# An attention, memory-bank and expert kernel: the second half's scores in one run, the bias on ScalarE, the last mixing in fp32, the first half's spread inputs on GpSimd

## What was changed

Seven pieces, all behind the attention:

- second half of the bank: the second half is turned earlier, its four score blocks stand in one run on TensorE, without the router's matmuls between them; ScalarE loads no other function table between the two halves, and the split of expert 1's weights stands ahead of the turned copy;
- the first half's router: its exponential is a power on GpSimd, and GpSimd makes the spread inputs; comparing and counting are done in halves, between other work of VectorE;
- VectorE's low parts of the normalised tokens go to GpSimd, and one of VectorE's pairs of gathered copies to ScalarE;
- the gates of the slots (`slot_probs`) are computed ahead of the first expert's second part;
- the bias is scaled on ScalarE, expert by expert, not by GpSimd in one run of eight;
- the mixing waits for the high and the low part each by itself;
- the last expert's result has a PSUM bank of its own and is mixed in fp32, without the split, each half of the tokens released by itself.

```diff
@@ buffers
+        def result_ps(e):
+            return (bank(0, 0) if e == E - 1 else bank(1, 1))[0:AS, 0:D]
+        ownT_last = region_t[0:AS, 2816:2816 + TOK]
@@ GpSimd
             split_first(0)
-            n = 2
-            for j, kind in ((0, "bank"), (1, "ln"), (0, "ln"), (1, "bank"), (1, "ln")):
...
-            pool.wait_ge(b2_in, 16)
-            pool.wait_ge(slot_ok, 1)
-            for e in range(E):
-                pool.tensor_scalar(b2_bc[:, e, :], b2_bc[:, e, :], slot_prob[:, e:e + 1], None, ALU.mult).then_inc(b2_scaled, 1)
-            for e in range(E):
+            bank_power(0, 3)
+            split_first(1, [0])
...
+            power()
+            pool.wait_ge(normed, 2 * NJ)
+            split_first(1, [1])
+            bank_power(1, 5)
...
+            power()
+            pool.wait_ge(larg_ok, 1)
+            pool.tensor_tensor(lexp[:, 0, :], euler[:, 0:1].to_broadcast([P, E]), larg[:, :], ALU.pow).then_inc(lexp_pool, 1)
+            pool.wait_ge(prob_ok, 1)
+            for dst, row, done in ((spread_in[0], own_column, spread_pool), (own_bound[0], tie_factor, bound_pool)):
+                for h in range(2):
+                    es = slice(h * EH, (h + 1) * EH)
+                    pool.tensor_tensor(dst[:, es], per_expert(prob[:, 0, es]), per_token(row[:, :]), ALU.mult).then_inc(done, 1)
...
+            def tokens_lo(j):
+                pool.wait_ge(xn_hi, j + 1)
+                pool.tensor_tensor(xn_split[:, 1, j, :], xn[:, j, :], xn_split[:, 0, j, :], ALU.subtract).then_inc(xn_lo, 1)
+            tokens_lo(0)
...
+            tokens_lo(1)
+            for e in range(E - 1):
                 pool.wait_ge(y_hi, e + 1)
@@ TensorE
             def expert_down(e):
...
-                if e:
+                if e == E - 1:
+                    pe.wait_ge(hid_in, 2 * (E - 1))
+                elif e:
                     pe.wait_ge(y_ok, e)
-                else:
-                    pe.wait_ge(slot_read, 1)
                 for m in range(HC):
-                    mm = pe.matmul(bank(1, 1)[0:AS, 0:D], h_act[:, e % 2, m, :], w2_sb[e % RING][:, m, :],
+                    mm = pe.matmul(result_ps(e), h_act[:, e % 2, m, :], w2_sb[e % RING][:, m, :],
                                    start=(m == 0), stop=(m == HC - 1))
             def mix(e):
                 pe.wait_ge(ownT_ok, e + 1)
-                pe.wait_ge(y_lo, e + 1)
                 for w in range(2):
+                    if w == 0:
+                        pe.wait_ge(y_hi, e + 1)
+                    else:
+                        pe.wait_ge(y_lo, e + 1)
...
+            def mix_last():
+                pe.wait_ge(ownT_ok, E)
+                pe.wait_ge(y_ok, E)
+                for j in range(NJ):
+                    pe.matmul(bank(1, 2 + j)[:, 0:D], ownT_last[:, j * P:(j + 1) * P], y_sb[:, (E - 1) % 2, :],
+                              start=False, stop=True).then_inc(mixed_last, 1)
@@ TensorE, order
             project(1)
-            bank_values(0, range(0, 11))
+            bank_values(0, range(0, 7))
             turn_x1(1)
+            bank_values(0, range(7, 11))
+            for n in range(4):
+                bank_scores(1, n)
             bank_values(0, range(11, NB))
-            bank_scores(1, 0)
             turn_x2(0)
-            bank_scores(1, 1)
-            router(0)
-            bank_scores(1, 2)
-            bank_scores(1, 3)
-            spread_prob(0)
             turn_bank(1, 0)
             turn_bank(1, 1)
+            router(0)
             bank_values(1, range(0, 4))
             turn_bank(1, 2)
             bank_values(1, range(4, 8))
             turn_bank(1, 3)
-            bank_values(1, range(8, NB))
+            bank_values(1, range(8, 12))
+            spread_prob(0, [0])
+            bank_values(1, range(12, NB))
+            spread_prob(0, [1])
             turn_x2(1)
+            router(1)
             gather(0)
-            router(1)
+            spread_prob(1)
             expert_up(0, slice(0, SLOTS))
-            spread_prob(1)
             expert_up(1, slice(0, SLOTS))
             gather(1)
+            slot_probs()
             expert_up(0, slice(SLOTS, AS))
-            slot_probs()
             turn_own(0)
+            pe.wait_ge(slot_read, 1)
...
-            mix(E - 1)
+            mix_last()
@@ ScalarE
             bank_turned(0, (2, 3))
+            first_hi(1)
             x1_turned(1)
-            first_hi(1)
-            load_table(ACT.Exp)
-            bank_norm(1, (0, 1))
-            router_exp(0)
-            bank_norm(1, (2, 3))
-            load_table(ACT.Gelu)
+            bank_norm(1, range(4))
             bank_gelu(1, 0)
...
             x2_turned(1)
-            gathered(0)
             router_exp(1)
+            gathered(0, range(2))
             tokens_hi(1)
             load_table(ACT.Gelu)
-            gathered(1)
+            gathered(1, [0])
...
+                if e == 0:
+                    act.wait_ge(b2_in, 16)
+                    act.wait_ge(slot_ok, 1)
+                act.mul(b2_bc[:, e, :], b2_bc[:, e, :], slot_prob[:, e:e + 1]).then_inc(b2_scaled, 1)
                 act.wait_ge(ownT_ps, e + 1)
...
-            result_hi(E - 1)
@@ VectorE, order
             x1_lo(1)
+            mean_square(1)
             residual2(0)
             ln = variance(x2, [0])
             x2_turned(0)
+            bank_turned(1, [0])
             router_max(0, ln)
+            bank_turned(1, [1])
+            router_prob()
+            bank_turned(1, [2, 3])
+            first = compare(0, 0)
+            count(0, 0, first)
             normalise(x2, [0], ln)
-            router_spread(0)
-            mean_square(1)
-            ranks(0)
-            bank_turned(1, range(4))
             residual2(1)
-            tokens_lo(0)
             ln = variance(x2, [1])
-            gathered(0)
+            second = compare(0, 1)
             router_max(1, ln)
+            count(0, 1, second)
+            positions(0)
+            router_spread()
             normalise(x2, [1], ln)
-            router_spread(1)
-            tokens_lo(1)
-            ranks(1)
...
+            positions(1)
...
-            add_b1(0)
             dve.wait_ge(slot_ps, 1)
...
+            add_b1(0)
...
-            dve.wait_ge(mixed, E)
             for j in range(NJ):
+                dve.wait_ge(mixed_last, j + 1)
                 dve.tensor_tensor(fin[:, j, :], bank(1, 2 + j)[:, 0:D], x2[:, j, :], ALU.add).then_inc(fin_ok, 1)
```

More of the change, by code:

```diff
@@ L19 @@
 GSCALE = 2.0 ** 14
+EULER = 2.718281828459045
 STAGES = 4
@@ L108, in perceiver_kernel @@
         qhT = region_a[:, 2048:4096].rearrange("p (m t) -> p m t", m=MC)
-        spread_in, own_bound = (region_p[:, 2048 + n * E * SEQ:2048 + (n + 1) * E * SEQ].rearrange("p (e t) -> p e t", e=E)
-                                for n in range(2))
+        spread_in, own_bound = ([r[:, n * E * SEQ:(n + 1) * E * SEQ].rearrange("p (e t) -> p e t", e=E)
+                                 for r in (region_w[:, :], region_p[:, 2048:3072])] for n in range(2))
         above = spread_in
@@ L437, in _, with split_first @@
                     pool.tensor_scalar(w1_sb[e][:, c], w1_sb[e][:, c], WSCALE, None, ALU.mult).then_inc(first_scaled, 1)
-            def split_first(e):
-                for c in range(DC):
+            def split_first(e, cs=range(DC)):
+                for c in cs:
                     pool.wait_ge(w1_hi, DC * e + c + 1)
@@ L442, in split_first, with bank_power @@
                                        ALU.subtract).then_inc(first_split, 1)
+            def bank_power(j, n):
+                pool.wait_ge(var_ok, n)
+                pool.tensor_tensor(rnorm[:, j:j + 1], msq[:, j:j + 1], mhalf[:, 0:1], ALU.pow).then_inc(rstd_ok, 1)
             split_first(0)
-            n = 2
-            for j, kind in ((0, "bank"), (1, "ln"), (0, "ln"), (1, "bank"), (1, "ln")):
[L446 to L450, removed]
-                else:
[L452 to L458, removed]
@@ new lines, in _ @@
+            lo, hi = 1, 2
+            pool.wait_ge(var_ok, 7)
+            power()
+            def tokens_lo(j):
+                pool.wait_ge(xn_hi, j + 1)
+                pool.tensor_tensor(xn_split[:, 1, j, :], xn[:, j, :], xn_split[:, 0, j, :], ALU.subtract).then_inc(xn_lo, 1)
+            tokens_lo(0)
+            pool.wait_ge(bank_ps, 4 * NJ)
+            for other in range(NJ):
+                pool.memset(own[:, 1 - other, :, other * SLOTS:(other + 1) * SLOTS], 0.0).then_inc(cleared, 1)
@@ L650, in router, with spread_prob @@
                 mm.then_inc(logit_ps, 1)
-            def spread_prob(j):
-                for h in range(2):
-                    pe.wait_ge(spread_ok, 2 * j + h + 1)
+            def spread_prob(j, hs=range(2)):
+                for h in hs:
+                    pe.wait_ge(spread_ok if j else spread_pool, h + 1)
                     pe.matmul(bank(j, 2 + h, EH * SEQ), same_batch[:, :],
```

(73 more changed lines are left out.)

59 lines of the change are left out of this document (37 added, 22 removed).

## What the kernel has to compute

```python
x = x + xattn(layernorm(x), ctx)          # x: 4 x 64 x 256, ctx: 4 x 1024 x 128, 16 heads of 64
x = x + bank(layernorm(x))                # 2048 memory keys and values of 256
x = x + ffn(layernorm(x))                 # 8 experts, hidden 1024

def bank(q):
    scores = einsum('btd,nd->btn', q, k)
    norm = norm(scores, axis=-1)
    return einsum('btn,no->bto', gelu(scores / norm * sqrt(2048)), v)

def ffn(x):                               # each expert takes its 17 best tokens of each batch row
    p = softmax(einsum('bsd,ed->bse', x, router_w)).swapaxes(1, 2)
    gate, idx = top_k(p, 17)
    h = gelu(einsum('becd,edh->bech', x[b, idx], w1) + b1)
    y = einsum('bech,ehd->becd', h, w2) + b2
    return zeros_like(x).at[b, idx].add(y * gate[..., None])
```

## Where the time went without the edit

| | |
|---|---|
| median of 3 runs | 228.65 us (228.55 to 232.82) |
| the profiled execution, its time | 228.53 us |
| its span in the trace | 226.7 us |
| PE busy | 207.9 us (92%) |
| ACT busy | 143.0 us (63%) |
| DVE busy | 128.1 us (56%) |
| POOL busy | 126.7 us (56%) |

### One profiled run, no edit

One profiled execution on the slowest core, in us unless ns is written; L12 is line 12 of the kernel. 1 busy time (PEld: TensorE's weight loads), 2 busy tenths in 40 slices (PEclk: granted clock), 3 DMA queues, 4 the chain that ended last, 5 costly groups with the idle time before them and its releaser, 6 DMA issues.

```text
span 226.7 us, 5280 instructions
## 1 busy us (share of the span) xinstructions
PE 207.9 (92%) x2159; PEld 157.4 (69%) x2159; DVE 128.1 (56%) x239; ACT 143.0 (63%) x245; POOL 126.7 (56%) x97
## 2 busy tenths in 40 slices
PE   0799989999999999999999999996976998999992
PEld 0666547877777877887789598853865776777750
DVE  2258876656657664536776116358368755666302
ACT  2267789888978979547667675188465854552210
POOL 2028569999999999996429960006300694111111
PEclk9999999999999999999999999998899699999999
DMA  6999999999999798795599999800400079762001
GB/s 183 336 407 425 321 203 233 171 160 134 203 169 199 145 199 164 134 197 95 95 313 382 246 194 320 292 26 1 185 3 0 6 279 320 257 192 72 3 0 46
DMA packets 68208, 41.44 MB, mean 183 GB/s; under 512 B 54604, under 2 KB 64532, under 8 KB 67860
## 3 DMA queue, kind: packets, MB, share of 16 engines
q1 hardware_dynamic: 68184, 41.10, 72.4%
HBM read 27.21 MB, written 0.26 MB: 121 GB/s over the span
## 4 chain that ended last, share of the span: by engine, by line
PE 68%; issue 16%; POOL 7%; DVE 4%; ACT 3%; POOLq 0%; DVEq 0%; ACTq 0%
PE ps L571 19%; PE ps L535 18%; PE ps L477 5%; POOL region_p L462 5%; PE ps L621 5%; PE ps L636 5%; PE ps L496 4%; PE ps L600 3%; POOL region_t L467 2%; PE ps L502 2%; PE ps L589 2%; PE ps L556 2%; PE ps L629 2%; DVE region_t L996 1%; DVE region L1055 1%
## 5 line engine op out<-in xcount | busy, mean ns | idle before, releaser
L1132 DVE TENSOR_REDUCE nmax<-ps 128x1 f32<-128x1024 f32 x32 | 39.1, 1223 | 25.9 <-PE ps L535 25.9
L571 PE MATMUL ps<-region_t,region_c 128*128 128x128 f16 x768 | 47.6, 219 | 0.0
L535 PE MATMUL ps<-region_x,region_q 128*128 128x512 f16 x192 | 46.5, 379 | 1.0 <-ACT region_p L860 1.0
L571 PEld LDWEIGHTS ps<-region_t,region_c 128*128 128x128 f16 x768 | 45.3, 98 | 3.0
L860 ACT ACTIVATE region_p<-ps,nbias 128x1024 f32<-128x1024 f32 x32 | 35.8, 1119 | 14.2 <-DVE nbias L1134 14.2
L407 POOL TENSOR_TENSOR region<-region_p,region 128x1024 f16<-128x1024 f32 x19 | 40.3, 2132 | 5.3 <-ACT region L845 4.8
L535 PEld LDWEIGHTS ps<-region_x,region_q 128*128 128x128 f16 x192 | 17.5, 98 | 18.0 <-issue 1.9
L996 DVE TENSOR_TENSOR region_t<-ps,region_t 128x512 f16<-128x512 f32 x34 | 22.1, 686 | 10.3 <-ACT region_t L900 5.4
L467 POOL TENSOR_TENSOR region_t<-region_t 68x256 f16<-68x256 f32 x8 | 5.3, 668 | 29.1 <-ACT region_t L935 29.1
L845 ACT CAST region<-region_p 128x1024 f16<-128x1024 f32 x18 | 18.8, 1046 | 0.5
L810 ACT CAST region_t<-ps 128x512 f16<-128x512 f32 x26 | 13.9, 588 | 6.9 <-PE ps L477 6.8
(11 more groups left out here) (162 smaller groups left out, 378.3 us busy)
## 6 DMA issues: line engine op xcount, KB each, us to landing
region<-in_L_ffn_w_dram SPq DMA_DIRECT2D x4, 1024.0 KB, 6.8
region_k<-in_L_ffn_w_dram SPq DMA_DIRECT2D x4, 1024.0 KB, 8.5
region_q<-in_L_ffn_w_dram SPq DMA_DIRECT2D x4, 1024.0 KB, 10.8
region_c<-in_L_ffn_w_dram SPq DMA_DIRECT2D x4, 1024.0 KB, 7.3
ctx_in<-in_ctx_dram SPq DMA_DIRECT2D x4, 512.0 KB, 7.6
region_k<-in_L_attn_v_dram SPq DMA_DIRECT2D x1, 2048.0 KB, 16.1
region<-in_L_attn_k_dram SPq DMA_DIRECT2D x1, 2048.0 KB, 18.8
region_a<-in_L_xattn_Wq_dram SPq DMA_DIRECT2D x2, 512.0 KB, 5.7
```

Of the source, the lines that this page charges most:

```text
L535: mm = pe.matmul(score_ps(g)[:, half * BANK:(half + 1) * BANK], qt[:, qw, b, 2 * t:2 * t + 2, :], ctxT[:, b % 2, cw, half * BANK:(half + 1 ...
L571: mm = pe.matmul(bank(1, PV)[:, q * P:(q + 1) * P], ctx_sb[:, b, cw, c], pT[:, g % TURNED, pw, c, :], start=(c == 0 and cw + pw == 0), sto ...
L1132: dve.tensor_reduce(nmax[:, g:g + 1], score_ps(g), AX.X, ALU.max, negate=True).then_inc(nmax_ok, 1)
```

## Expected

Bound: a chain across TensorE, ScalarE and VectorE from 143 to 178 us, then full TensorE in the expert loop. 1.9 + 0.2 + 0.7 + 1.5 = 4.3 us, discounted to about 4.0: 224.6 us, range 222.4 to 226.8.

## Measured

Faster: a run takes 2.4% less time than it did.

The changed kernel takes 223.21 us (223.03 to 223.34, 4 runs). The ratio to the kernel before, whose runs of 232.74 and 232.82 us came in a slower state of the core and are left out, is 0.9764, with a 95% interval of 0.9740 to 0.9787: faster by 2.1 to 2.6%. The profiled execution took 223.03 us, with a span of 221.2 us against 226.7. The chain of work that ended last goes mostly through TensorE (87% of the span), with 2% on POOL.

The account below looks back on a forecast made before the run.

Parts of the forecast that it names:

- the likeliest case: Whole kernel: time within 2% of the kernel before, given a chance of 0.57.
- the case that had been given a chance of 0.39: Whole kernel: faster than the kernel before by over 2%, chance 0.39.
- The second half's bank: Tokens turned earlier, no router work between scores, no table load: Gelu 2.0 us sooner, about 1.9 us kept at the gathering.
- The gates: Experts' start: the gates' 0.67 us move into the wait for gathered copies; counted 0.2 us, as gathering waits behind up-projections.
- The bias on ScalarE: Experts' start: eight bias products leave GpSimd, where the first mixing waits 0.66 us, for ScalarE's slack at no cost: 0.7 us.
- The end: Last mixing: two fp32 matmuls replace the split, additions about 1.3 us sooner; with the result's own bank counted as 1.5 us.
- The result's own bank: End of the kernel: a separate bank for the last result saves some 0.2 us.
- The discount for VectorE and GpSimd slowing each other: Taken off the 4.3 us sum for the two engines slowing each other, leaving about 4.0 us.
- the slower case: GpSimd's power and products late, or VectorE's counting holding the residual, while TensorE's clock falls longer: 5 us, 229.5 us; chance 0.04.

## Looking back

### Why the range held and the gain was larger than forecast

The forecast was 224.6 us, 222.4 to 226.8, with within 2% as the likeliest case. The kernel came to 223.21 us, faster by 2.4%: inside the range, but the case that had been given a chance of 0.39. The main cause is TensorE's order in the second half's bank: tokens turned as soon as they are normalised, four score blocks in one run. With only that order put back (and the places of VectorE's and GpSimd's work that hang on it) the kernel took 226.64 us, and the work behind the second half's output projection was 3.07 us longer at the last addition, of the 5.91 us that the change gained there. That 3.07 is rather too large for the order's share, since this kernel's second half left the bank 0.46 us later than even the kernel before. Distances here are counted from the start of that projection, which itself differs by up to 1.6 us between traces.

Point by point:

- *The second half's bank, forecast 1.9 us.* It gave 2.77 us where the second half's tokens have their positions among an expert's 17. The mechanism was right, and the direct part too: the Gelu started at 154.23 us instead of 156.16, 1.93 us, or 2.34 us counted from the output projection. Of these the order makes 1.84 us, as putting it back shows; the other 0.5 us fits the table load that is gone, which no run took alone. What the sum left out is the clock. In the kernel before, TensorE stood still from 154.9 to 156.9 us; apart from the start and the end, the page before has one of TensorE's two least busy slices there, 153.0 to 158.7 us at 60 to 70%. The other is 170.0 to 175.7 us; from 176 to 187 us TensorE was 90% busy or more, so the reading that it was least busy up to 187 us was wrong. Behind that wait the granted clock fell to 0.50, which is the 1.2 GHz level, and the first twelve matmuls with the bank's values took 2.30 us; in the changed kernel they take 1.47 at 1.00 (2.4 GHz). With the order put back they took 2.72 us at 0.50. The Trainium skill (TensorE: Matmul & The Clock Gate, What's actually happening) says that the throttled state is the default and that activity releases it; the traces agree, since matmuls added to the kernel before in its waits, whose results nobody reads, kept the clock at 1.00 there and brought the second half's residual, the addition that ends its bank, 0.86 us forward. In the changed kernel about half of that is left, 0.42 us more gain at the residual than at the Gelu; the rest fits the first half's router and spreading matmuls, which now stand among the values.
- *The gates, forecast 0.2 us.* The sum let their 0.67 us move into the wait for the gathered copies. That mechanism held, and the size was too small: with only the gates put back, that wait was 0.73 us instead of 0.23, and the first down-projection started 0.63 us later, the span ended 0.66 us later by distance. In time this does not show (222.79 and 222.99 us in two runs, 224.80 and 224.84 in two, against 223.21). What the sum missed is that earlier gates also start what hangs on them sooner: they came 4.14 us sooner, where the positions came 2.77 us sooner.
- *The bias on ScalarE, forecast 0.7 us.* This step failed. With the bias put back on GpSimd the changed kernel took 222.57 us, not more than 223.21. What kept the first mixing waiting in the kernel before was not that GpSimd did the products but when it could begin: gates at 177.33 us, eight products of 10.77 us in all, then the low part. With the gates at 173.60 us GpSimd's products are done in time. On ScalarE a product of 0.49 us stands ahead of the copy that the next transposition waits for, and TensorE idles 0.33 us for it. So of the pieces taken alone this one costs, some 0.4 us, once the gates are early. With late gates, moving the bias to ScalarE does pay: with both put back the kernel took 225.24 us (224.83 to 225.68), with the gates alone 223.90 (222.79 to 224.84). Gates and bias together, forecast at 0.9 us, gave 1.62 us: 2.77 gained at the positions, 4.39 at the first mixing.
- *The end, forecast 1.5 us.* Right in size. From the last result's scaling to the end of the span the work took 4.37 us instead of 5.48, 1.11 us less for a forecast of 1.3; with the split mixing put back it took 5.28. The result's own bank, forecast at 0.2 us, gave about 0.4: the last down-projection starts 0.44 us behind the start of the mixing ahead of it instead of 0.83, since it no longer waits 0.23 us for VectorE to read the bank. No run took that bank away alone.
- *The first down-projection, not in the sum.* It fell from 4.99 to 3.62 us, 1.37 us, because its clock stayed at 1.00; in the kernel before the clock was 0.59 from 178 to 182 us. In the kernel before that cost nothing by itself, since GpSimd held the mixing: with matmuls added there, the down-projection also took 3.62 us, and the mixing then waited 1.76 us for GpSimd instead of 0.66. In the changed kernel GpSimd is in time, and a slow down-projection would have taken part of the gain back. TensorE's waits ahead of it are shorter (1.1 us for the second gathering and 0.7 us for its copies in the trace before, none and 0.2 us after), and the low clock falls into the routing now, where the granted clock is 0.57 from 168 to 172 us. No cost of that shows in the time: the changed kernel took 223.03 us in the run with a mean clock of 0.989 and 223.09 in one with 0.999. With gates and bias both put back the down-projection took 4.63 us; with the gates alone put back it took 3.62 in the one execution that was profiled, so where the low clock falls hangs on more than the order of the gates.
- *The discount for VectorE and GpSimd slowing each other, and the slower case.* No run shows the discount of 0.3 us by itself, and the measured gain, larger than the whole sum, has no sign of it. The slower case did not come: GpSimd's power took 1.65 us and its four products 0.6 us each, but the spread inputs were needed only behind the third group of values, and counting half by half did not hold the residual: 164.12 us against 166.47.

The forecast fell short, then, at two places: by 0.9 us in the bank, about half of it the low clock that went, since the sum took every matmul at the length it had in the trace; and by 0.7 us at the experts' start, where it paid the bias for what the earlier gates did.

Left open: why the kernel with only the gates put back ran in two groups 2 us apart; what the first half's power and spreading on GpSimd are worth by themselves; and what the table load, the separate waits of the mixing and the last result's bank are worth, none of which was tried alone.

### What to carry to other kernels

Where TensorE waits in a chain, look at the granted clock behind the wait: a shorter wait can give back the slow matmuls that followed it as well. Here twelve matmuls fell from 2.30 to 1.47 us, and putting one order back cost 1.84 us of chain and some 1.4 us behind it, most of it the clock. It pays only where no other engine holds the work behind those matmuls. Before a piece of work is moved off an engine, find out whether its length or its start makes others wait; here an earlier start was enough, and the move itself cost time. Work moved to an engine "with slack" should not stand ahead of what the busy engine waits for.

### What the runs showed of the hardware that I had not expected

- GpSimd's power of eight columns of 128 rows took 1.65 us, where one column took 0.55: by these two the cost grows by some 0.16 us a column. ScalarE's exponential of the same shape took 0.36 us, with 0.19 us to read its sum.
- GpSimd's product of a 68x256 tile with one number per row took 1.35 us (10.77 us for eight), twice its subtraction of two tiles of that size with an fp16 result (0.66 us). In other executions the eight took 9.89 to 10.80 us. ScalarE took 0.49 us for the same product. The Trainium skill (GPSIMD Engine Reference, 3.1 Elementwise) puts the cost of a `tensor_tensor` down to its two inputs, whose reads take turns. Here the form with one tile and one number per row is the slower one.
- Waits filled with matmuls that compute nothing of use kept the clock at 1.00 in those places. In the profiled execution the clock fell behind a later wait instead (0.66 from 189 to 194 us); in seven of ten runs the mean clock stayed at 0.998 or more.
